# Cross-attention queries projected from the raw input, with centred weights

### Which function is being tuned?

```python
def _layernorm(x, axis=-1, eps=1e-05):
    m = jnp.mean(x, axis=axis, keepdims=True)
    v = jnp.var(x, axis=axis, keepdims=True)
    return (x - m) / jnp.sqrt(v + eps)
...
x = x + _L0_xattn_ref(_layernorm(x), ctx, mask, Wq, Wk, Wv, Wo)      # q = n @ Wq.T
x = x + _L0_ffn_ref(_layernorm(x), ...)                              # 8 experts, gates of 2
x = x + _L1_xattn_ref(ctx, _layernorm(x), ...)                       # queries from the second argument, biases
x = x + _L1_ffn_ref(_layernorm(x), ...)
x = x + _L2_xattn_ref(_layernorm(x), ctx, key_mask, mask, ...)       # masked
x = x + _L2_ffn_ref(_layernorm(x), ...)
x = x + _L3_xattn_ref(_layernorm(x), ctx, ctx, ...)                  # biases
x = x + _L3_ffn_ref(_layernorm(x), ...)     # convolution, self-attention, norm, experts, norm
```

### Which lines change?

`scale` is dropped for the queries. `turn` transposes the raw X, and so waits for the last `weigh` alone; `project` multiplies it with weights from which the mean over the input is taken: `less_mean` makes I - 1/128, `centre` multiplies it with the weights, `centred` copies the product back to WQ. In attentions 0 and 2 `high` and `rest` multiply by RSTD as they read the projection. In attentions 1 and 3 a new step `full` on VectorE computes projection * RSTD + bias into XN, from where `high` and `rest` read; the bias rows are made once (`bias`, `bias_kept`). `biased` waits for `turn` and `stats` in place of `scale`. The second tile's first two maxima of attention 2 wait for the last two of the first tile. Attention 4 is as before. All of `LEAD` is new, and PATIENCE is 0.000303 after 0.000311, so that the order on every engine is another. The lists that register the new steps are left out.

```diff
@@
 SWITCH = 0.106
 BEGIN = 0.75
 SETTLE, RATE = 1.0, 205.0
-PATIENCE = 0.000311
+PATIENCE = 0.000303
 MODES = {"scores": "rows", "scores_t": "rows", "sums": "columns"}
 
 PAUSE, SPARE, FILL_US = 0.36, 0.14, 0.216
@@ LEAD @@
-        "act": 572.0, "act_load": -127.0, ("act_load", "wv0"): -550.0, "added": 303.0, "divide": -57.0, ("divide", 1, 0): 1028.0, ("divide", 2, 0): 125.0,
...
+        "act": -33.0, ("act", 0, 0): 274.0, "bias_kept": -71.0, "c_kept": 46.0, "convolved": -407.0, "divide": -105.0, ("divide", 0, 1): 179.0,
...
@@
     add(("natural", "k", 4), weights(4, "k"), ("first_keys",), us=0.355, behind=[("exponentials", 0, 1)])
     for what, a in [("q", a) for a in BIASED_Q] + [("k", 4)]:
         add(("spread", what, a), load("cols"), ("identity",), us=0.25, behind=[("maxima", 0, 1, 15)] if a > 1 else ())
+    add(("less_mean",), ("identity",), us=0.25, rank=20.0)
+    for a in range(4):
+        add(("centre", a), ("less_mean",), ("natural", "q", a), us=0.223, takes=[("centre", a)])
+        add(("centred", a), ("centre", a), us=0.169, empties=("centre", a))
+    for a in (1, 3):
+        add(("bias", a), ("spread", "q", a), ("ones", "rows"), us=0.223, takes=[("bias", a)])
+        add(("bias_kept", a), ("bias", a), us=0.169, empties=("bias", a))
     add(("stairs",), ("exps", 0, 0, 0), us=1.6)
     for t in range(NT):
         add(("unseen", t, 0), load("mask2"), us=1.5, behind=[("parts", 1, 1, 3)])
@@
     def norm(name, l, t, *after):
         add(("stats", name, l, t), *after, us=0.607)
         add(("root", name, l, t), ("stats", name, l, t), ("fixed",), us=0.53)
-        add(("scale", name, l, t), ("root", name, l, t), us=0.255)
+        if name != "q":
+            add(("scale", name, l, t), ("root", name, l, t), us=0.255)
 
     def attention(a, t):
         own = a == 4
@@
         if not own:
             norm("q", a, t, ("weigh", a - 1, t, NE - 1) if a else load("x"))
             if a:
-                add(("biased", a, t), ("scale", "q", a, t), load("rows"), us=0.42)
-            add(("turn", a, t), ("scale", "q", a, t), ("identity",), us=0.109, takes=[("turn", a, t)])
+                add(("biased", a, t), ("turn", a, t), ("stats", "q", a, t), load("rows"), us=0.42)
+            add(("turn", a, t), ("weigh", a - 1, t, NE - 1) if a else load("x"), ("identity",), us=0.109, takes=[("turn", a, t)])
             add(("kept", a, t), ("turn", a, t), us=0.168, empties=("turn", a, t), rank=rank)
-        bias = [("spread", "q", a), ("ones", "rows")] if a in BIASED_Q else []
-        add(("project", a, t), ("own",) if own else ("kept", a, t), ("natural", "q", a), *bias, us=0.446 if bias else 0.223,
+        bias = [("spread", "q", a), ("ones", "rows")] if own else []
+        add(("project", a, t), ("own",) if own else ("kept", a, t), ("natural", "q", a) if own else ("centred", a), *bias, us=0.446 if bias else 0.223,
             takes=[("project", a, t)])
-        add(("high", a, t), ("project", a, t), ("ones", "queries"), us=copy(384))
-        add(("rest", a, t), ("high", a, t), us=0.197, empties=("project", a, t))
+        if a in (1, 3):
+            add(("full", a, t), ("project", a, t), ("root", "q", a, t), ("bias_kept", a), us=0.21, empties=("project", a, t))
+        add(("high", a, t), ("full" if a in (1, 3) else "project", a, t), None if own else ("root", "q", a, t), ("ones", "queries"), us=copy(384))
+        add(("rest", a, t), ("high", a, t), us=0.197, empties=None if a in (1, 3) else ("project", a, t))
         add(("mid", a, t), ("rest", a, t), us=0.2)
         add(("low", a, t), ("mid", a, t), us=0.197)
         for g in range(2):
@@
                 takes=[("score", a, t, 2 * p + m) for m in range(2)])
             for m in range(2):
                 h = 2 * p + m
-                add(("maxima", a, t, h), ("scores", a, t, p), ("maxima", a, t, h - 2) if masked and h >= 2 else None,
+                add(("maxima", a, t, h), ("scores", a, t, p), ("maxima", a, t, h - 2) if masked and h >= 2 else ("maxima", 2, 0, 14 + h) if (a, t) == (2, 1) else None,
                     ("stairs",) if (a, t) == (1, 0) else ("unseen", t, 0) if a == 2 else None,
                     us=0.607 if masked else 0.598 if a < 4 else 0.331, empties=("score", a, t, h),
                     behind=[("maxima", a, t, h - 1)] if m else [("maxima", *two[0][:2], 2 * two[0][2] + 1)] if two else ())
@@
                 pool.affine_select(out=IDF[:, :], in_=IDF[:, :], compare_op=ALU.not_equal, fill=1.0, base=0,
                                    pattern=[[-1, P]], channel_multiplier=1).then_inc(*ends("identity"))
 
+            def less_mean():
+                pool.wait_ge(*done("identity"))
+                pool.tensor_scalar(OR[:, :], IDF[:, :], -1.0 / P, None, ALU.add).then_inc(*ends("less_mean"))
+
             def identity_b():
                 pool.wait_ge(*done("identity"))
                 pool.tensor_copy(IDB[:, :], IDF[:, :]).then_inc(*ends("identity_b"))
@@
 
             def biased(a, t):
                 pool.wait_ge(*loaded("rows"))
-                pool.wait_ge(*done("scale", "q", a, t))
+                pool.wait_ge(*done("turn", a, t))
+                pool.wait_ge(*done("stats", "q", a, t))
                 pool.tensor_tensor(X[:, t, :], X[:, t, :], row(f"bo{a}"), ALU.add).then_inc(*ends("biased"))
 
             def forward_bias(t):
@@
                 act.wait_ge(*done("forward_turn", l, t))
                 copy(XNT[:, tile(t)], bank("forward", l, t)[:, 0:P]).then_inc(*ends("forward_kept"))
 
+            def centred(a):
+                act.wait_ge(*done("centre", a))
+                copy(query_weights(a), bank("centre", a)[:, 0:P]).then_inc(*ends("centred"))
+
+            def bias_kept(a):
+                act.wait_ge(*done("bias", a))
+                copy(bias_rows("q", a), bank("bias", a)[:, 0:P]).then_inc(*ends("bias_kept"))
+
             def high(a, t):
                 if a == 0 and t == 0:
                     act.wait_ge(*done("ones", "queries"))
-                act.wait_ge(*done("project", a, t))
-                copy(query_blocks(t, Q_HI),
-                     bank("project", a, t)[:, 0:P].rearrange("q (h e) -> q h e", e=DH).unsqueeze(2).to_broadcast([P, HEADS, len(Q_HI), DH]))\
-                    .then_inc(*ends("high"))
+                if a < 4:
+                    act.wait_ge(*done("root", "q", a, t))
+                act.wait_ge(*done("full" if a in (1, 3) else "project", a, t))
+                q = XN[:, t, :] if a in (1, 3) else bank("project", a, t)[:, 0:P]
+                x = q.rearrange("q (h e) -> q h e", e=DH).unsqueeze(2).to_broadcast([P, HEADS, len(Q_HI), DH])
+                if a in (0, 2):
+                    act.activation(query_blocks(t, Q_HI), x, ACT.Copy, scale=RSTD[:, t:t + 1]).then_inc(*ends("high"))
+                else:
+                    copy(query_blocks(t, Q_HI), x).then_inc(*ends("high"))
 
             def shifted(a, t, o):
                 act.wait_ge(*done("shift_rows", a, t, o))
@@
             def by_head(x):
                 return x.rearrange("q (h e) -> q h e", e=DH)
 
+            def full(a, t):
+                dve.wait_ge(*done("bias_kept", a))
+                dve.wait_ge(*done("root", "q", a, t))
+                dve.wait_ge(*done("project", a, t))
+                dve.scalar_tensor_tensor(XN[:, t, :], bank("project", a, t)[:, 0:P], RSTD[:, t:t + 1], bias_rows("q", a), ALU.mult, ALU.add)\
+                   .then_inc(*ends("full"))
+
             def rest(a, t):
                 x = DH * Q_HI[0]
                 dve.wait_ge(*done("high", a, t))
-                tt(by_head(QREST[:, t, :]), by_head(bank("project", a, t)[:, 0:P]), HQ[:, t, :, x:x + DH], ALU.subtract)\
-                    .then_inc(*ends("rest"))
+                if a in (0, 2):
+                    dve.scalar_tensor_tensor(by_head(QREST[:, t, :]), by_head(bank("project", a, t)[:, 0:P]), RSTD[:, t:t + 1], HQ[:, t, :, x:x + DH],
+                                             ALU.mult, ALU.subtract).then_inc(*ends("rest"))
+                else:
+                    q = XN[:, t, :] if a < 4 else bank("project", a, t)[:, 0:P]
+                    tt(by_head(QREST[:, t, :]), by_head(q), HQ[:, t, :, x:x + DH], ALU.subtract).then_inc(*ends("rest"))
 
             def mid(a, t):
                 dve.wait_ge(*done("rest", a, t))
@@
                         dve.wait_ge(*(done("unseen", t, 0) if a == 2 else done("stairs")))
                     if h >= 2:
                         dve.wait_ge(*done("maxima", a, t, h - 2))
+                    elif (a, t) == (2, 1):
+                        dve.wait_ge(*done("maxima", 2, 0, 14 + h))
                     dve.tensor_tensor_reduce(SEEN[:, h % 2, :], x, NEG2[:, t, :] if a == 2 else NEGC[:, :], 1.0,
                                              NEG * 4, ALU.add, ALU.max, m).then_inc(*ends("maxima"))
                 else:
@@
                     ins = pe.matmul(bank("values", a)[:, tile(k)], CTX[:, tile(k)], WA[:, a, 2, :], start=True, stop=True)
```

(50 more changed lines are left out.)

13 lines of the change are left out of this document (5 added, 8 removed).

### What did one profiled run look like?

How to read it: one execution, slowest core, us unless ns; L and a number is a source line. 1 busy time by engine, 2 the same in 40 slices (tenths; PEclk the granted TensorE clock), 3 DMA queues, 4 the chain that set the end, 5 groups by cost and what they waited for, 6 DMA issues and landing times.

```text
span 274.1 us, 8504 instructions; the slowest of 8 cores (273.7 to 274.7 us)
## 1 busy us (share of the span) xinstructions
PE 261.2 (95%) x3231; PEld 195.6 (71%) x3231; DVE 186.4 (68%) x596; ACT 162.1 (59%) x345; POOL 63.7 (23%) x161
## 2 busy tenths in 40 slices
PE   7999999999999999999999999999999998999993
PEld 3655678999966668999874635999756574554992
DVE  3699977574299985576796693787999833753223
ACT  2848898665756687323347758533477961481661
POOL 9164212032011149031002011451021101110200
PEclk9999999999999999999999999999999999999998
DMA  4566647996749401000366000003800000000000
GB/s 94 204 209 194 153 158 171 256 226 201 218 83 287 87 2 41 0 4 0 115 195 213 4 0 2 2 4 101 262 22 2 2 4 4 0 2 0 2 0 10
DMA packets 11814, 24.21 MB, mean 88 GB/s; under 512 B 2768, under 2 KB 6496, under 8 KB 11488
## 3 DMA queue, kind: packets, MB, share of 16 engines
q1 hardware_dynamic: 11488, 23.55, 30.9%
q10 hardware_dynamic: 288, 0.13, 0.2%
HBM read 21.25 MB, written 2.42 MB: 86 GB/s over the span
## 4 chain that ended last, share of the span: by engine, by line
PE 71%; DVE 12%; issue 9%; ACT 5%; POOL 2%; POOLq 0%; DVEq 0%; ACTq 0%
PE PS L1654 18%; PE PS L1665 11%; PE PS L1602 9%; DVE NM L1245 7%; PE PS L1582 6%; PE PS L1464 5%; PE PS L1562 5%; PE PS L1534 3%; PE PS L1579 3%; ACT PT L1051 3%; PE PS L1611 1%; PE PS L1524 1%; PE PS L1624 1%; DVE SEEN L1242 1%; PE PS L1493 1%
## 5 line engine op out<-in xcount | busy, mean ns | idle before, releaser
L1051 ACT ACTIVATE PT<-PS 128x1024 f32<-128x1024 f32 (+2 forms) x72 | 65.6, 944 | 11.7 <-PE PS L1582 9.1
L1245 DVE TENSOR_REDUCE NM<-PS 128x1 f32<-128x512 f32 (+1 forms) x96 | 55.2, 633 | 1.3 <-PE PS L1562 1.2
L1654 PE MATMUL PS<-XNT,W 128*128 128x128 f32 (+1 forms) x384 | 48.6, 277 | 0.5 <-ACT XNT L1007 0.5
L1665 PE MATMUL PS<-W,H 128*128 128x128 f32 (+1 forms) x352 | 48.5, 279 | 0.1
L1654 PEld LDWEIGHTS PS<-XNT,W 128*128 128x128 f32 (+1 forms) x384 | 45.2, 187 | 1.6 <-issue 1.0
L1665 PEld LDWEIGHTS PS<-W,H 128*128 128x128 f32 (+1 forms) x352 | 43.2, 192 | 1.2 <-DVE H L1349 0.6
L1075 ACT ACTIVATE H<-PS,C 128x128 f32<-128x128 f32 x96 | 27.5, 369 | 13.8 <-PE PS L1654 7.8
L1602 PE MATMUL PS<-PT,V 128*32 128x128 f32 (+3 forms) x1088 | 35.2, 271 | 0.2
L1080 ACT ACTIVATE HG<-PS 128x256 f32<-128x256 f32 x40 | 15.2, 383 | 31.0 <-PE PS L1654 27.6
L1464 PE MATMUL PS<-WARM 128*128 128x512 bf16 x101 | 30.0, 408 | 1.4 <-DVE WARM L1165 1.4
L1602 PEld LDWEIGHTS PS<-PT,V 128*32 128x32 f32 x1088 | 27.1, 110 | 5.2 <-issue 1.6
(11 more groups left out here) (191 smaller groups left out, 331.1 us busy)
## 6 DMA issues: line engine op xcount, KB each, us to landing
W<-in_we SPq DMA_DIRECT2D x16, 512.0 KB, 4.3
W<-in_we SPq DMA_DIRECT2D x8, 544.0 KB, 5.1
W<-in_we SPq DMA_DIRECT2D x8, 384.0 KB, 4.3
k_rows<-KPARTS SPq DMA_DIRECT2D x6, 192.0 KB, 3.1
KOPS<-k_rows SPq DMA_DIRECT2D x6, 192.0 KB
WA<-in_wattn SPq DMA_DIRECT2D x4, 256.0 KB, 5.2
k_rows<-KPARTS SPq DMA_DIRECT2D x6, 128.0 KB, 4.7
KOPS<-k_rows SPq DMA_DIRECT2D x6, 128.0 KB
```

Source lines behind the costliest of these rows:

```text
L1051: act.activation(o, x, ACT.Exp, scale=SCALE).then_inc(*ends("exps"))
L1245: dve.tensor_reduce(m, x, AX.X, ALU.max).then_inc(*ends("maxima"))
L1654: ins = pe.matmul(o[0:z, tile(2 * i + j)], W[:, wslot(l, e), w:w + z], x, start=True, stop=True)
L1665: ins = pe.matmul(bank("y", l, t, e)[:, 0:P], H[0:z, v % 4, j, :], W[0:z, wslot(l, e), w:w + P], start=(c == 0), stop=(c == last_chunk(l)) ...
```

### How long did it take before?

| | |
|---|---|
| three runs | 276.79, 281.49, 309.91 us; median 281.49 |
| profiled execution | 277.74 us, its span 274.1 us (slowest of the profile 274.7 us) |
| granted TensorE clock, cores | 0.996 to 1.000 |
| busy, share of the span | PE 95%, PEld 71%, DVE 68%, ACT 59%, POOL 23% |
| chain that ended last | PE 71%, DVE 12%, issue 9%, ACT 5%, POOL 2% |
| products of constant data | 101, together 30.0 us of PE |

### What happened to the run time?

Run time went up by 1.5%.

| | before | after |
|---|---|---|
| all executions | 276.58, 276.79, 281.49, 309.91 us | 280.85, 281.35, 285.68, 288.44 us |
| median | 279.14 us | 283.51 us |
| ratio, 95% interval | | 1.0151 [1.0122, 1.0180] |
| profiled execution, its span | 277.74 us, 274.7 us | 281.35 us, 278.9 us |
| median span of a core at full clock | 274.4 us | 278.0 us |

The kernel became slower by 1.5%. The time is that of the slowest core, and single cores of most of these kernels lose some clock in some executions; the ratio leaves out the executions that lost more (281.49, 309.91, 285.68 and 288.44 us), and the last row is the median over all cores of all executions whose mean granted clock was at least 0.994.

The account below looks back on a forecast made before the run. The prediction took TensorE to bound most of the kernel, with the change acting in the seams before cross-attentions. From the profiled 277.7 us it reckoned 277.7 - 3 + 0.25, about 275.0 us, likely 271.0 to 278.3.

Parts of the forecast that it names:

- The chain loses at most about 2 us: Between an expert block and the next cross-attention: transposition, copy and projection beside statistics and root, no scale; at most about 2 us.
- Three seams are exposed by half, one and half: Seams of (1,1), (2,1) and (3,1), counted half, one and half exposed: two chains of 1.5 us, 3 us saved.
- the eight chains: Query chains; four, of a pair's first tile or attention 0, run under expert work or key preparation and give nothing.
- The bias form gives back 0.3 us: Attentions 1 and 3, where a bias is added: the fused multiply-add takes back some 0.3 us.
- a wait for the root may remain: In the shortened query chain: a wait for the root may be left; no size given.
- Six products and six copies cost 0.25 us: Centring weights and spreading biases, less four bias products in the projections; most can lie in idle time: 0.25 us cost.
- The new order is worth plus or minus 2 us: Every stage of the kernel: the new order touches all of them, taken as plus or minus 2 us.
- The way to the other side: In-order queues put early transposition or weights' products before ready work; seams wait about 1 us per stage, near 283.5 us; slower by over 2%: 0.08.

### Why was the prediction wrong?

**What was measured.** The prediction was 275.0 us, slightly faster. The kernel went from 279.14 to 283.51 us, ratio 1.0151 [1.0122, 1.0180]; over the cores that kept their clock ("at full clock"), from 274.4 to 278.0 us.

**The main cause.** The new arithmetic, run in the order of the kernel before ("the old order"), shortened no chain and cost 1.9 us, and the new order delayed the steps of attention (1,0). Of the 3.6 us, 1.7 are the new order of the steps between 60 and 105 us: with the old order put back in that stretch alone a core at full clock took 276.3 us, as it did with the old order everywhere. There the first scores of the first tile came 1.9 us later behind expert products, and VectorE made the second tile's queries (0.35, 0.28, 0.29, 0.29 and 0.42 us) and a step of the keys (0.69 us) ahead of maxima of the first tile, whose second exponential began at 87.24 for 83.36 us. That these very steps are the 1.7 us is read from the trace; the run shows it for the stretch as a whole. The other 1.9 us remain with the new arithmetic in the old order (276.3 us), 1.7 of them again by the last exponential of (1,0). Of the 1.9 us 0.4 to 0.9 go with the six products and copies (275.9 us without them). The rest was not separated by a run and stays open: it can be the fused multiply-add `full`, its waits, the scaled reads or the wait added to the first maxima of (2,1). The traces speak against the last two, as without the six products and copies nothing more is lost between the last exponential of (1,0) and the last `weigh` of (2,1) (0.7 us behind at both).

**Step by step.**

- *The chain loses at most about 2 us, as the scale instruction is gone and the transposition runs beside the statistics.* In the changed kernel it is 1.8, 4.1 and 1.8 us shorter, from the last expert to the low part of the queries of (1,1), (2,1) and (3,1). But by itself the arithmetic shortened nothing: in the old order the chains take 7.1, 9.5 and 6.0 us with it, where they took 6.7, 9.4 and 6.0. The new order with the old arithmetic has 5.3, 5.2 and 5.2, so the arithmetic adds 0.5 us, nothing and 0.9 to what the order gives. Each step starts at its place in its engine's sequence: before, the statistics of (2,1) began at 143.79 and the scale only at 148.74 us, behind maxima of the first tile.
- *Three seams are exposed by half, one and half, so two chains of 1.5 us come off: 3 us.* This is the step that failed. With the new arithmetic and the old order nothing came off, and the kernel took 1.9 us more. The exposure, too, was wrong. It was read from an idle gap: VectorE waited 3.09 us for the high part of (2,1). But an idle wait shows only that the engine had nothing to do. When the queries of (2,1) were made so early, in the old order, that their chain took 6.3 us for 9.5 and its scores began 2.5 us sooner, its exponentials ended 0.5 us later and the span stayed 276.3 us. That kernel also had extra constant products and reached attention 2 0.7 us later, so some 0.5 us may have come back, not 1.5. For the other two seams the kernel before shows it without an experiment. VectorE's timeline before, around (1,1) and around (3,1):

```profile
86.96 0.29 DVE L1232 TENSOR_TENSOR HQ<-QREST,HQ 128x128 bf16<-128x128 f32 x1
87.17 0.68 DVE L1242 CUSTOM_DVE_ANT_0 SEEN<-PS,NEGC 128x512 f32<-128x512 f32 x1
...
90.02 1.28 DVE L1245 TENSOR_REDUCE NM<-PS 128x1 f32<-128x512 f32 x2
```

```profile
205.75 0.29 DVE L1232 TENSOR_TENSOR HQ<-QREST,HQ 128x128 bf16<-128x128 f32 x1
205.96 1.28 DVE L1245 TENSOR_REDUCE NM<-PS 128x1 f32<-128x512 f32 x2
...
207.55 1.87 DVE L1245 TENSOR_REDUCE NM<-PS 128x1 f32<-128x512 f32 x3
```

  L1232 is `low`, the last step that splits the queries. It ends at 87.25 and 206.04; what follows with no gap are maxima of the first tile and the placing of the queries, and the maxima of the second tile start at 90.02 and, within the last line, at 208.15, right behind the first tile's last. VectorE had no idle time there that a shorter chain could have removed; it could only have changed the order of its work. The prediction's own row for (3,1) has VectorE busy 10.42 of 11 us. (Of the eight chains five, not four, belong to a first tile or to attention 0; the three that were counted are the right ones.)
- *The bias form gives back 0.3 us, and a wait for the root may remain.* `full` takes 0.35 us, as the scale did. What the estimate left out is that multiplying by the factor where the projection is read costs time too: the high part takes 0.58 us where it took 0.49, and `rest` 0.35 where it took 0.29, both in attentions 0 and 2.
- *Six products and six copies cost 0.25 us.* In the old order they cost 0.4 to 0.9 us, in the changed kernel nothing (278.0 us with and without them). Near enough, and it couldn't turn the outcome.
- *The new order is worth plus or minus 2 us.* With the new arithmetic it costs 1.7 us, inside that. But the term was taken as independent of the others, and it isn't: with the old arithmetic the same order costs 8.0 us (282.4 for 274.4 us). In it the new arithmetic is worth 4.4 us, in the old one it costs 1.9.
- *The way to the other side: in-order queues put early steps of the new order ahead of ready ones, and all seams wait longer, 283.5 us.* The mechanism is seen, but not its spread: the loss isn't 1 us at each stage. It is there once, by the last exponential of (1,0) at 97 us (97.27 for 93.71), and 3.5 us are still there at the end; and 1.9 of the 3.6 us aren't the order's. That the time is met (283.51) is luck: the sum starts at the profiled 277.7 us, and the profiled execution after took 281.35.

The trace shows the mechanism as one queue for each engine that is served in the order of the program: at 82.90 VectorE does the second tile's `full` although the scores for two maxima of the first tile are written by 80.17, and these maxima begin at 83.17 and 85.23. The Trainium skill says the same in "PSUM — Partial Sum Buffer", section "Engine vs sequencer instructions": the queues of ScalarE, VectorE and GpSimd are strict FIFO, and matrix products start and complete in program order. The trace agrees for VectorE: these two maxima wait 3.0 and 5.1 us with their scores written, behind steps that stand first in the program.

On the scaled read: the copy of 128x384 with a scale taken from a column of SBUF takes 581 ns, the one without 491 ns, 90 ns more. The Trainium skill, "ScalarE: Activation LUTs", section "What ACT_TABLE_LOAD costs", gives about 93 ns for each such pointer operand, and these runs agree.

### What carries over to other kernels?

Before a chain is priced, look at where its steps stand in each engine's sequence: a step that is dropped makes the chain shorter only if the steps behind it move forward, and here none of three chains became shorter until the order changed. Then look at what the engine does between the chain's last step and its first consumer: where other work fills that time without a gap, a shorter chain has nothing to remove there, and an idle gap is no proof that it is worth something. In a kernel of statically ordered in-order queues an arithmetic change and its new order have to be measured as a pair, and in all four pairings: here the arithmetic saved 4.4 us in one order and cost 1.9 in the other. The first stretch in which the milestones part is the one to lay out again, here 60 to 105 us, where the old order gives 1.7 us back to a core at full clock.

### What did the runs show of the hardware?

- The time of the slowest of eight cores hides gains of this size. With the 60 to 105 us stretch in the old order a core at full clock was 1.7 us faster than the changed kernel, yet the time was 282.11 us, as in each of the four executions one or two cores had a mean granted clock of 0.978 to 0.986 (TensorE at half clock for 6.83 us from 94 us in the profile) and took some 3 us more.
- These falls came with the same program on some cores and in some executions only, in the kernel before too. About seven more constant products in TensorE's pauses before the fall didn't keep it away (again 6.83 us from 93.9 us).
- A small fp32 product isn't made cheap by fewer columns: with 8 in place of 128 its weight load still took 192 ns, and the product 256 ns for 275 (medians).
- TensorE stood idle for 0.51 us at 90.2 us on one core with nothing in the profile to wait for ("issue"), in the kernel without the six products in the old order; this core had been 0.84 us ahead of the one with the products until then. What the pause is was not tried.
